# Query and key as two fp32r parts of 48 rows, two heads stacked on partitions 0 and 64, in the attention of a two-layer kernel

## The chip, the cores and the metric

The program runs on one core of one Trainium2 chip. The metric is the device time in microseconds (us) of one execution. The matrix engine is TensorE (PE in the rows; PEld is its weight load), the others are VectorE (DVE), ScalarE (ACT), GpSimd (POOL) and SyncE (SP), which only issues transfers here.

## What is computed

The reference has two layers over x of shape 4 x 1024 x 256 (batch, positions, width). The part that the change touches is the attention of the first layer:

```python
xn = _layernorm(x)
q = einsum('bld,dhe->blhe', xn, Wq)      # 16 heads of 16
k = einsum('bld,dhe->blhe', xn, Wk)
v = einsum('bld,dhe->blhe', xn, Wv)
a = einsum('bqhd,bkhd->bhqk', q, k) / Dh ** 0.5
a = where(tril, a, -inf)
a = softmax(a)
o = einsum('bhqk,bkhd->bqhd', a, v)
s = einsum('blhe,hed->bld', o, Wout)
g = _silu(mixture_of_8_experts(xn))      # router, top 2, capacity 640
x = x + s * g
```

The second layer (a linear recurrence over the positions beside a gated feed-forward block) follows and is not touched.

## The kernel before

The work is four stages, one after the other, each with one program for each engine, written out by hand and tied by semaphores.

**Projection** (`build_project`, L115 on). Layernorm, router, and then 8 chunks (`body`, two of 512 positions for each of 4 batch rows). In a chunk, `m` runs over 4 blocks: two of query, two of key, each 128 rows (8 heads) by 512 positions. For a block TensorE forms `qk` by six fp32r matmuls (`split_product`, L104), ScalarE writes its first part to `parts` (L444), VectorE the rest (L589), ScalarE the second part (`mid`, L436), GpSimd the third (L319), and SyncE stores all parts to `qk_parts` in DRAM (L277). Between the blocks VectorE runs one step of a bisection for the experts' capacities (`bit`, `limit`, `trial`, `over`, `count`, L572 to L598), whose sum over partitions TensorE forms (L375). GpSimd also makes the low part of the next chunk's input (`low_rows`, L310).

**Attention** (`build_attend`). A unit is one batch row and four heads (a quad `q`); there are 16 units. For each unit SyncE loads `qst` and `kst` from `qk_parts` (`load_term`, L758): the product of two sums of parts is taken in one matmul, by stacking the parts along the contraction: a group of 16 rows for each of the 6 pairs in `TERMS`, 96 rows of bf16. Each unit goes through the scores twice:

- *Row tiles* (`row_tile`, L873): 48 tiles of 128 queries by up to 512 keys, 12 for each head (`HALVES`, in the order of `TILES`, head by head). TensorE writes `score`, VectorE takes the maximum of each row, with the causal mask where the tile touches the diagonal (L989) and without it elsewhere (L993). There are three `score` banks; the matmul waits for `max_done` of three tiles before.
- *Turned tiles* (L918): 12 steps (`STEPS`), in each four heads, `scoreT` of 128 keys by 512, 384, 256 or 128 queries. The negated row maximum rides along as three more rows (`MAXROWS`), against rows of ones in `kst`. ScalarE applies exp (L964), GpSimd cuts the diagonal blocks (L839), and `values` (L899) multiplies with v two steps later (`LAG`): four heads of 17 output columns on partitions 0, 32, 64 and 96 of `outps`. There are three `scoreT` banks as well.

The order on TensorE is written in `slot`: for each head of the step one turned tile, then one row tile of the next unit (of the one after it from step 8 on, `FIRST_TILES`); behind the pair of head 2 the four value products of two steps before; then head 3. So each step has four row tiles. At step 9 (`TURN_MAX`) the maxima of the next unit, split into parts by VectorE at steps 7 and 8 (`split_max`, L1005 to L1020), are turned by TensorE (`turn_max`, L879), copied by ScalarE (L948) and sent by SyncE into rows 96 to 98 of `qst` (`max_rows`, L775). The first turned tile of the next unit waits for them (`max_in`). Outputs are turned at steps 3 and 7 (`turn_out`, L887) and divided by VectorE at steps 4 and 8 (`normalise`, L1026, L1029). Step 2 loads a later unit's quad.

Before the first step the 48 row tiles of unit 0 and 16 of unit 1 run alone. In the last batch row ScalarE and GpSimd also prepare the experts.

**Experts** and **the rest** (`build_experts`, `build_finish`) use fp32r matmuls in three products, as `split_product` has them.

Of the kernel before, what the change touches and what calls it, by code (L numbers as in the profile page):

```python
# [17 lines left out]
F32 = mybir.dt.float32  # L18
# [8 lines left out]
P = 128  # L27
# [10 lines left out]
PARTS = 3  # L38
# [9 lines left out]
TERMS = [(0, 0), (0, 1), (1, 0), (1, 1), (0, 2), (2, 0)]  # L48
# [31 lines left out]
def build_constants(nc, ctx, g):  # L80
# [5 lines left out]
    g.identb = sb("identb", [P, P], BF16)  # L86
    filled = ctx.enter_context(nc.semaphore("filled"))
    cut = ctx.enter_context(nc.semaphore("cut"))
    with nc.Block() as block:
        @block.gpsimd  # L90
        def _(pool):
            nc.gpsimd.memset(g.ident[:, :], 0.0).then_inc(filled, 1)
            nc.gpsimd.memset(g.identb[:, :], 0.0).then_inc(filled, 1)
            pool.wait_ge(filled, 2)
            for t in (g.ident, g.identb):
                nc.gpsimd.affine_select(out=t[:, :], in_=t[:, :], compare_op=ALU.not_equal, fill=1.0,
                                        base=0, pattern=[[-1, P]], channel_multiplier=1).then_inc(cut, 1)
            pool.wait_ge(cut, 2)
# [13 lines left out]
def build_project(nc, g, x, Wq, Wk, Wv, router_w):  # L112
# [6 lines left out]
    with ExitStack() as ctx:  # L119
# [31 lines left out]
        rest = two("rest", [P, CHUNK])  # L151
        parts = two("parts", [P, MC, PARTS, CHUNK], BF16)
# [56 lines left out]
        rest_done = sem("rest_done")  # L209
        mid_done = sem("mid_done")  # L210
# [41 lines left out]
        with nc.Block() as block:  # L252
            @block.sync
            def _(sp):
# [17 lines left out]
                for i in range(0, B):  # L272
                    for s in range(2):
                        n = i * 2 + s
                        for m in range(MC):
                            sp.wait_ge(lo_done, PRIME + n * MC + m + 1)
                            sp.dma_start(g.qk_parts[m // KC, :, (m % KC) * P:(m % KC + 1) * P, chunk(i, s)].rearrange(  # L277
                                "r p t -> p r t"), parts[s][:, m, :, :]).then_inc(stored[s], 16)
# [10 lines left out]
            def _(pool):  # L289
# [37 lines left out]
            def _(pe):  # L327
# [33 lines left out]
                def query_key(n, s, m):  # L361
                    pe.wait_ge(rest_done, PRIME + n * MC + m - 1)
# [31 lines left out]
                pe.wait_ge(rest_done, PRIME + 2 * B * MC)  # L394
# [7 lines left out]
            def _(act):  # L402
# [31 lines left out]
                def mid(n, s, m):  # L434
                    act.wait_ge(rest_done, PRIME + n * MC + m + 1)
                    nc.scalar.copy(parts[s][:, m, 1, :], rest[m % 2][:, :]).then_inc(mid_done, 1)  # L436

                def body(i, s, more):
# [3 lines left out]
                    for m in range(MC):  # L442
                        act.wait_ge(qk_done, PRIME + n * MC + m + 1)
                        nc.scalar.mul(parts[s][:, m, 0, :], qk[m % 2][:, :], DH ** -0.5 if m < KC else 1.0).then_inc(hi_done, 1)  # L444
                        if m:
                            mid(n, s, m - 1)
# [4 lines left out]
                    mid(n, s, MC - 1)  # L451
# [1517 lines left out]
```

## Time and profile before

| | |
|---|---|
| median of 3 runs | 1394.76 us (1393.32 to 1396.11) |
| profiled execution, its own time | 1390.35 us |
| its span, first to last instruction | 1388.6 us |
| mean granted TensorE clock | 0.956 of 2.4 GHz |
| busy, share of the span | PE 90%, PEld 64%, DVE 72%, ACT 50%, POOL 24% |
| projection chunks | about 57 to 164 us |
| attention | about 175 to 691 us, its steps from 231 us |
| experts and the rest | 697 us to the end |

### The profile page before, as it was taken

To read this page: it belongs to the slowest core of one execution; us is meant where nothing else is said; L and a number is where in the kernel's file an instruction comes from. 1 tells how busy PE (TensorE), PEld (TensorE's weight loads), DVE (VectorE), ACT (ScalarE), POOL (GpSimd) and SP (SyncE) were. 2 spreads that over 40 slices of the span, in tenths; PEclk is the share of its full clock that TensorE was granted. 3 is DMA by queue.
4 is the path that set the end of the run, shared out by engine and by line. 5 is a ranking of instruction groups with operands and counts; after the bars stand their busy time and mean duration, and the time that the engine had idled before them with its cause. 6 is when DMAs were issued, how large, how long until landed. Compare 5 with 4: busy or idle time off the path is not lost. (4 is left out here: it accounts for less than half of the span.)

```text
span 1388.6 us, 23173 instructions
## 1 busy us (share of the span) xinstructions
PE 1249.5 (90%) x8203; PEld 885.3 (64%) x8203; DVE 1006.1 (72%) x2607; ACT 701.1 (50%) x1462; POOL 338.7 (24%) x378
## 2 busy tenths in 40 slices
PE   6777547999999999999789999999978789999997
PEld 6666412333333333333289999999967778888887
DVE  7799967999999999988045564555633478888873
ACT  3355302777777777787644454455523433333332
POOL 1066471112111122277400000000030444444110
PEclk9999855999999999999989999999989899999999
DMA  8067798354566446621133123331220712222100
GB/s 299 2 154 177 162 157 166 51 79 63 75 85 87 67 63 84 84 66 52 56 141 129 50 92 118 130 129 39 103 99 32 219 31 62 69 69 70 37 16 31
DMA packets 119443, 128.28 MB, mean 92 GB/s; under 512 B 45140, under 2 KB 96022, under 8 KB 119328
## 3 DMA queue, kind: packets, MB, share of 16 engines
q1 hardware_dynamic: 112704, 112.37, 35.6%
q0 software_dynamic: 6144, 13.65, 3.6%
q10 hardware_dynamic: 480, 0.79, 0.4%
q8 instruction: 65, 1.06, 0.3%
q14 instruction: 50, 0.41, 0.1%
HBM read 85.08 MB, written 44.43 MB: 93 GB/s over the span
## 5 line engine op out<-in xcount | busy, mean ns | idle before, releaser
L964 ACT ACTIVATE probs<-scoreT 128x512 f32<-128x512 f32 (+3 forms) x768 | 329.1, 496 | 127.4 <-PE scoreT L918 122.0
L873 PE MATMUL score<-kst,qst 96*128 96x512 bf16 (+3 forms) x768 | 253.1, 345 | 28.8 <-DMA vst<-v_rows 22.7
L989 DVE CUSTOM_DVE_ANT_0 score<-score,queue 128x512 f32<-128x512 f32 (+3 forms) x512 | 245.4, 506 | 42.1 <-PE score L873 36.4
L918 PE MATMUL scoreT<-qst,kst 99*128 99x512 bf16 (+3 forms) x768 | 240.6, 333 | 10.1 <-issue 6.0
L918 PEld LDWEIGHTS scoreT<-qst,kst 99*128 99x128 bf16 x768 | 74.7, 99 | 189.8 <-ACT probs L964 135.1
L993 DVE TENSOR_REDUCE rowmax<-score 128x1 f32<-128x512 f32 x256 | 175.6, 686 | 6.8 <-PE score L873 6.7
L899 PE MATMUL outps<-probs,vst 128*17 128x512 f32 (+3 forms) x1536 | 161.9, 493 | 2.4 <-POOL probs L839 1.7
L839 POOL TENSOR_SCALAR_AFFINE_SELECT probs<-probs 128x512 f32<-128x512 f32 x128 | 81.9, 640 | 330.7 <-ACT probs L964 330.6
L873 PEld LDWEIGHTS score<-kst,qst 96*128 96x128 bf16 x768 | 76.1, 99 | 92.0 <-DMA vst<-v_rows 23.1
L1300 ACT CAST hhi<-hidden 128x320 fp32r<-128x320 f32 x128 | 59.0, 461 | 125.4 <-DVE hidden L1355 125.4
L1359 DVE TENSOR_TENSOR hlo<-hidden,hhi 128x320 fp32r<-128x320 f32 x128 | 65.1, 509 | 77.8 <-ACT hhi L1300 77.8
L1355 DVE TENSOR_TENSOR hidden<-act_out,ups 128x320 f32<-128x320 f32 x128 | 62.3, 487 | 62.7 <-ACT act_out L1296 40.3
L1206 POOL TENSOR_SCALAR fresh<-fresh 128x1536 f32<-128x1536 int32 x2 | 8.2, 4096 | 327.6 <-DMA fresh<-in_L_attn_Wout 327.6
L1725 ACT CAST fhhi<-fhidden 128x512 fp32r<-128x512 f32 x48 | 29.8, 621 | 86.3 <-DVE fhidden L1857 86.3
L989 DVE DVE_READ_ACCUMULATOR2_ANT rowmax<- 128x1 f32 x512 | 72.7, 142 | 0.0
L107 PE MATMUL yps<-split,fhhi 128*128 128x256 f32 x224 | 65.0, 290 | 6.8 <-DVE fhlo L1780 4.6
L1569 POOL DMA_INDIRECT answer<-answers,index x64 | 63.4, 991 | 23.5 <-issue 17.1
L819 POOL DMA_INDIRECT queues<-xn_all,slots x64 | 63.1, 986 | 15.5 <-issue 14.1
L899 PEld LDWEIGHTS outps<-probs,vst 128*17 128x17 f32 x1536 | 25.8, 95 | 62.8 <-ACT probs L964 45.8
L108 PE MATMUL yps<-split,fhlo 128*128 128x256 f32 x224 | 64.3, 287 | 0.0
L109 PE MATMUL yps<-split,fhhi 128*128 128x256 f32 x224 | 64.2, 287 | 0.0
L1296 ACT ACTIVATE act_out<-gps 128x320 f32<-128x320 f32 x128 | 55.5, 433 | 5.4 <-PE gps L109 5.4
(287 smaller groups left out, 3226.8 us busy)
## 6 DMA issues: line engine op xcount, KB each, us to landing
qk_parts<-parts SPq DMA_DIRECT2D x32, 384.0 KB, 2.7
qst<-qk_parts SPq DMA_DIRECT2D x96, 128.0 KB, 7.4
kst<-qk_parts SPq DMA_DIRECT2D x90, 128.0 KB, 7.9
fresh<-in_L_ffn_wg SPq DMA_DIRECT2D x8, 1024.0 KB, 7.1
fresh<-in_L_ffn_wu SPq DMA_DIRECT2D x8, 1024.0 KB, 9.1
raw<-in_L_ffn_wd SPq DMA_DIRECT2D x8, 1024.0 KB, 11.3
queues<-zeros SPq DMA_DIRECT2D x10, 512.0 KB, 7.1
queue<-queues SPq DMA_DIRECT2D x8, 640.0 KB, 5.1
```

The source lines that it names most:

```text
L107: nc.tensor.matmul(out, left[0], right[0], start=first, stop=False)
L108: nc.tensor.matmul(out, left[1], right[0], start=False, stop=False)
L109: return nc.tensor.matmul(out, left[0], right[1], start=False, stop=last)
L839: nc.gpsimd.affine_select(out=tile, in_=tile, compare_op=ALU.is_ge, fill=0.0, base=0, pattern=[[0, 4], [1, P]], channel_multiplier=-1).the ...
L873: nc.tensor.matmul(bank[:, 0:width], qst[q][0:STACK, h, qt * P:(qt + 1) * P], kst[q][0:STACK, h, k0:k0 + width], start=True, stop=True).th ...
L899: mm = nc.tensor.matmul(outps[32 * h:32 * h + VW, off:BANK], vst[q][:, j, h * VW:(h + 1) * VW], probs[s % 3][:, h, off:BANK], start=j == 0 ...
L918: nc.tensor.matmul(scoreT[m % NTURNED][:, off:BANK], kst[q][:, h, j * P:(j + 1) * P], qst[q][:, h, qc * BANK + off:(qc + 1) * BANK], start ...
L964: nc.scalar.activation(probs[s % 3][:, h, off:BANK], scoreT[m % NTURNED][:, off:BANK], ACT.Exp).then_inc(exp_done, 1)
L989: nc.vector.tensor_tensor_reduce(out=bank, in0=bank, in1=causal[:, BANK - width:BANK], scale=1.0, scalar=-3e38, op0=ALU.add, op1=ALU.max, ...
L993: nc.vector.tensor_reduce(top, bank, AX.X, ALU.max).then_inc(max_done, 1)
L1359: nc.vector.tensor_tensor(hlo[:, f, cols], hidden[n % 2][:, :], hhi[:, f, cols].bitcast(F32), ALU.subtract).then_inc(hlo_done, 1)
L1569: nc.gpsimd.indirect_dma_start(answer[k][s][:, t, :], None, g.answers, bass.IndirectOffsetOnAxis(ap=index[s][:, k, t:t + 1], axis=0)).then ...
```

## The change

Query and key are kept as two parts of fp32r (a 4-byte type) instead of three of bf16. `TERMS` falls to three pairs, so a head's stack has 48 rows (50 with the two rows of its maximum). Two heads share a tile: even heads lie on partitions 0 to 47, odd ones on 64 to 111. The order of heads is changed so that a turned tile and the row tile behind it lie on different halves, the row tiles are ordered by width instead of by head, and no such matmul is narrower than 256 columns (`NARROW`).

```diff
-PARTS = 3
+PARTS = 2
-TERMS = [(0, 0), (0, 1), (1, 0), (1, 1), (0, 2), (2, 0)]
+TERMS = [(0, 0), (0, 1), (1, 0)]
...
-        rest = two("rest", [P, CHUNK])
-        parts = two("parts", [P, MC, PARTS, CHUNK], BF16)
+        parts = two("parts", [P, MC, PARTS, CHUNK], F32R)
...
                 def body(i, s, more):
                     n = i * 2 + s
-                    for m in range(MC):
-                        if 1 <= m <= KC and more:
-                            low_rows(n + 1, i + s, 1 - s, m - 1)
-                        pool.wait_ge(mid_done, PRIME + n * MC + m + 1)
-                        nc.gpsimd.tensor_tensor(parts[s][:, m, 2, :], rest[m % 2][:, :], parts[s][:, m, 1, :],
-                                                ALU.subtract).then_inc(lo_done, 1)
+                    if more:
+                        for c in range(KC):
+                            low_rows(n + 1, i + s, 1 - s, c)
...
-                def mid(n, s, m):
-                    act.wait_ge(rest_done, PRIME + n * MC + m + 1)
-                    nc.scalar.copy(parts[s][:, m, 1, :], rest[m % 2][:, :]).then_inc(mid_done, 1)
...
-                        dve.wait_ge(lo_done, PRIME + n * MC + m - 1)
-                        nc.vector.scalar_tensor_tensor(out=rest[m % 2][:, :], in0=qk[m % 2][:, :],
+                        nc.vector.scalar_tensor_tensor(out=parts[s][:, m, 1, :], in0=qk[m % 2][:, :],
...
-HALVES = [(3, 0), (0, 0), (7, 0), (6, 1), (4, 0), (1, 0), (5, 0), (5, 1), (7, 1), (2, 0), (6, 0), (4, 1)]
-TILES = [(h, qt, half) for h in range(4) for qt, half in HALVES]
+HALVES = [(3, 0), (2, 0), (1, 0), (0, 0), (7, 1), (6, 1), (5, 1), (4, 1), (4, 0), (5, 0), (6, 0), (7, 0)]
+TURNED_HEADS = (0, 2, 1, 3)
+ROW_HEADS = (1, 3, 0, 2)
+TILES = [(h, qt, half) for qt, half in HALVES for h in ROW_HEADS]
+NARROW = 2 * P
+GROUP = 64
+PAIRS = 2
...
-        qst = [sb(f"qst{q}", [STACK + MAXROWS, 4, L], BF16) for q in range(QUADS)]
-        kst = [sb(f"kst{q}", [STACK + MAXROWS, 4, L], BF16) for q in range(QUADS)]
+        qst = [sb(f"qst{q}", [P, PAIRS, L], F32R) for q in range(QUADS)]
+        kst = [sb(f"kst{q}", [P, PAIRS, L], F32R) for q in range(QUADS)]
...
+        LOADS = 2 * 2 * len(TERMS) + 1
+        MAXSTEPS = 3
+
+        def rows_of(h, count):
+
+            return slice(GROUP * (h % 2), GROUP * (h % 2) + count), h // 2
...
-            eng.dma_start(st[q][n * DH:(n + 1) * DH, :, :],
...
+            for a in range(2):
+                eng.dma_start(st[q][GROUP * a + n * DH:GROUP * a + (n + 1) * DH, :, :].bitcast(F32),
...
                     for r in range(MAXROWS):
-                        sp.dma_start(qst[q][STACK + r:STACK + r + 1, :, :].rearrange("o h t -> o (h t)"),
-                                     maxturned[r * 4 * QT:(r + 1) * 4 * QT, :]).then_inc(max_in[q], 16)
+                        for a in range(2):
+                            row, first = GROUP * a + STACK + r, (2 * r + a) * PAIRS * QT
+                            sp.dma_start(qst[q][row:row + 1, :, :].rearrange("o h t -> o (h t)").bitcast(F32),
+                                         maxturned[first:first + PAIRS * QT, :].bitcast(F32)).then_inc(max_in[q], 16)
...
-                for q in range(QUADS // 2, QUADS):
-                    nc.gpsimd.memset(kst[q][STACK:STACK + MAXROWS, :, :], 1.0).then_inc(ones_set, 1)
+                nc.gpsimd.memset(ones, 1.0).then_inc(ones_set, 1)
...
-                    nc.tensor.matmul(bank[:, 0:width], qst[q][0:STACK, h, qt * P:(qt + 1) * P],
-                                     kst[q][0:STACK, h, k0:k0 + width], start=True, stop=True).then_inc(score_done, 1)
+                    wide = max(width, NARROW)
+                    part, pair = rows_of(h, STACK)
+                    nc.tensor.matmul(bank[:, 0:wide], qst[q][part, pair, qt * P:(qt + 1) * P],
+                                     kst[q][part, pair, k0:k0 + wide], start=True, stop=True).then_inc(score_done, 1)
...
-                    for h in range(4):
-                        m = 4 * s + h
+                    for n, h in enumerate(TURNED_HEADS):
+                        m = 4 * s + n
...
+                            low = min(off, BANK - NARROW)
+                            part, pair = rows_of(h, STACK + MAXROWS)
+                            nc.tensor.matmul(scoreT[m % NTURNED][:, low:BANK], kst[q][part, pair, j * P:(j + 1) * P],
+                                             qst[q][part, pair, qc * BANK + low:(qc + 1) * BANK],
...
+                act.wait_ge(ones_set, PRIME + 2)
+                for q in range(QUADS):
+                    for a in range(2):
+                        for r in range(MAXROWS):
+                            row = GROUP * a + STACK + r
+                            act.dma_start(kst[q][row:row + 1, :, :].rearrange("o h t -> o (h t)").bitcast(F32), ones).then_inc(ones_in, 16)
...
-                    if step == 3:
-                        nc.vector.tensor_copy(maxparts[:, 1, :, :], maxrest[:, :, :]).then_inc(max_step, 1)
-                    if step == 4:
-                        nc.vector.tensor_tensor(maxrest[:, :, :], maxrest[:, :, :], maxparts[:, 1, :, :],
-                                                ALU.subtract).then_inc(max_step, 1)
-                    if step == 5:
-                        nc.vector.tensor_copy(maxparts[:, 2, :, :], maxrest[:, :, :]).then_inc(max_step, 1)
```

The order on TensorE where one unit of the attention ends and the next begins (steps 11 and 0; `scoreT` is a turned tile, `score` a row tile, `outps` the value products, the numbers partitions by columns). Before:

```order
L918 MATMUL scoreT<-qst,kst 128x128 [waits exp_done]
L873 MATMUL score<-kst,qst 128x512 [waits max_done]
L899 MATMUL outps<-probs,vst 17x384 [waits mask_done,exp_done]
L899 MATMUL outps<-probs,vst 17x384 x3
L918 MATMUL scoreT<-qst,kst 128x128 [waits exp_done]
L873 MATMUL score<-kst,qst 128x384 [waits max_done]
L918 MATMUL scoreT<-qst,kst 128x512 [waits exp_done,max_in1]
L873 MATMUL score<-kst,qst 128x512 [waits max_done]
L918 MATMUL scoreT<-qst,kst 128x512 [waits exp_done]
L873 MATMUL score<-kst,qst 128x256 [waits max_done]
```

Now:

```order
L916 MATMUL scoreT<-qst,kst 128x256 [waits exp_done]
L870 MATMUL score<-kst,qst 128x256 [waits max_done]
L895 MATMUL outps<-probs,vst 17x384 [waits mask_done,exp_done]
L895 MATMUL outps<-probs,vst 17x384 x3
L916 MATMUL scoreT<-qst,kst 128x256 [waits exp_done]
L870 MATMUL score<-kst,qst 128x256 [waits max_done]
L916 MATMUL scoreT<-qst,kst 128x512 [waits exp_done,max_in1]
L870 MATMUL score<-kst,qst 128x512 [waits max_done]
L916 MATMUL scoreT<-qst,kst 128x512 [waits exp_done]
L870 MATMUL score<-kst,qst 128x512 [waits max_done]
```

The engine, the waits and the count of rows are the same; each row tile now has the width of the turned tile ahead of it, and the narrowest have 256 columns where they had 128.

GpSimd's order in the projection chunks (`split` is the low part of the next chunk's input, `parts` the third part of query and key). Before:

```order
L310 TENSOR_TENSOR split<-turned_all,split 128x512 x2
L319 TENSOR_TENSOR parts<-rest,parts 128x512
L310 TENSOR_TENSOR split<-turned_all,split 128x512
L319 TENSOR_TENSOR parts<-rest,parts 128x512
L310 TENSOR_TENSOR split<-turned_all,split 128x512
L319 TENSOR_TENSOR parts<-rest,parts 128x512 x3
```

Now:

```order
L304 ISA
L304 TENSOR_TENSOR split<-turned_all,split 128x512 [waits pxhi_done] x16
L246 UNCONDITIONAL_BRANCH
L807 UNCONDITIONAL_BRANCH [waits barrier_Pool_Activation_PE_DVE_SP_gather]
L845 MEMSET queue 128x512
```

The 32 subtractions for the third part are gone, and the two of each chunk for the next input stand together.

## Rows read from the trace of the kernel before

**Rows 1.** Busy by stretch: us, PE, PEld, DVE, ACT, POOL, clock, DMA share, GB/s

```profile
60.00:163.00 103.00, 75.28 (x411) 61.03 (x411) 95.38 (x241) 49.52 (x78) 57.10 (x46) 1.00 0.68 155
191.00:231.00 40.00, 28.66 (x66) 6.87 (x67) 32.51 (x113) 0.26 (x1) 14.80 (x16) 0.50 1.07 193
...
260.00:602.00 342.00, 339.03 (x2416) 121.92 (x2412) 315.70 (x1081) 256.62 (x615) 69.42 (x104) 1.00 0.57 78
```

**Rows 2.** Waits, 260 to 602 us: total us, times, longest us

```profile
DVE score L989 <- PE score L873: 19.8, 48, 0.5
```

**Rows 3.** Timeline of PE in the attention: start us, us, instruction

```profile
423.20 1.05 PE L899 MATMUL outps<-probs,vst 128*17 128x512 f32 x8
424.19 0.39 PE L918 MATMUL scoreT<-qst,kst 99*128 99x512 bf16 x1
424.41 0.33 PE L873 MATMUL score<-kst,qst 96*128 96x384 bf16 x1
```

**Rows 4.** Timeline of PE, second layer, fp32r of 512 columns; the last starts four later

```profile
1225.41 0.39 PE L109 MATMUL gate_bank<-xlo,split 128*128 128x512 f32 x1
...
1226.34 0.40 PE L107 MATMUL up_bank<-xhi,split 128*128 128x512 f32 x1
```

**Rows 5.** The same for 256 columns; the last starts five later

```profile
1219.81 0.28 PE L108 MATMUL yps<-split,fhlo 128*128 128x256 f32 x1
...
1220.39 0.28 PE L107 MATMUL yps<-split,fhhi 128*128 128x256 f32 x1
```

**Rows 6.** Weight loads by line and form: busy us, mean ns, idle before

```profile
L918 PEld LDWEIGHTS scoreT<-qst,kst 99*128 99x128 bf16 x768 | 74.7, 99 | 189.8 <-ACT probs L964 135.1 <-issue 22.2
...
L107 PEld LDWEIGHTS yps<-split,fhhi 128*128 128x128 f32 x224 | 44.0, 196 | 7.9 <-DVE fhlo L1780 4.8 <-DVE fhlo L1862 2.7
```

**Rows 7.** Timeline of DVE in the attention

```profile
402.04 0.33 DVE L989 CUSTOM_DVE_ANT_0 score<-score,queue 128x128 f32<-128x128 f32 x1
...
402.29 0.69 DVE L993 TENSOR_REDUCE rowmax<-score 128x1 f32<-128x512 f32 x1
...
412.85 0.69 DVE L989 CUSTOM_DVE_ANT_0 score<-score,queue 128x512 f32<-128x512 f32 x1
...
413.46 0.60 DVE L989 CUSTOM_DVE_ANT_0 score<-score,queue 128x384 f32<-128x384 f32 x1
...
413.98 0.69 DVE L993 TENSOR_REDUCE rowmax<-score 128x1 f32<-128x512 f32 x1
```

**Rows 8.** DVE by line and form, 260 to 602 us: one of three small steps

```profile
L1017 DVE TENSOR_TENSOR maxrest<-maxrest,maxparts 128x32 f32<-128x32 f32 x12 | 2.3, 192 | 0.4
```

**Rows 9.** Timeline from the turning of the maxima to the next unit's first tile

```profile
425.10 0.26 PE L879 MATMUL small<-identb,maxparts 128*96 128x128 bf16 x1
...
426.23 1.78 SPq L775 DMA_DIRECT2D qst<-maxturned  x3
...
431.42 0.38 PE L918 MATMUL scoreT<-qst,kst 99*128 99x512 bf16 x1
```

**Rows 10.** DMA issues: engine, count, KB each, median us from issue to landing

```profile
qst<-maxturned SPq DMA_DIRECT2D x48, 8.0 KB, 1.9
```

**Rows 11.** DVE in the projection, 60 to 163 us, by line and form

```profile
L596 DVE TENSOR_SCALAR bit<-bit 128x8 int32<-128x8 int32 x32 | 19.3, 602 | 0.0
...
L572 DVE TENSOR_TENSOR trial<-limit,bit 128x8 int32<-128x8 int32 x32 | 12.2, 382 | 1.1
```

**Rows 12.** Timeline of DVE and POOL in one chunk of the projection

```profile
128.82 0.16 DVE L596 TENSOR_SCALAR bit<-bit 128x8 int32<-128x8 int32 x1
...
130.92 1.17 POOL L319 TENSOR_TENSOR parts<-rest,parts 128x512 bf16<-128x512 f32 x1 [2.43 <-ACT parts L436]
...
131.28 0.84 DVE L596 TENSOR_SCALAR bit<-bit 128x8 int32<-128x8 int32 x1
...
132.05 1.29 POOL L310 TENSOR_TENSOR split<-turned_all,split 128x512 fp32r<-128x512 f32 x1
...
132.22 1.15 DVE L572 TENSOR_TENSOR trial<-limit,bit 128x8 int32<-128x8 int32 x1
```

More of the change, by code:

```diff
@@ L92, in _ @@
             nc.gpsimd.memset(g.ident[:, :], 0.0).then_inc(filled, 1)
[L93 to L98, printed above, removed]
+            pool.wait_ge(filled, 1)
+            nc.gpsimd.affine_select(out=g.ident[:, :], in_=g.ident[:, :], compare_op=ALU.not_equal, fill=1.0,
+                                    base=0, pattern=[[-1, P]], channel_multiplier=1).then_inc(cut, 1)
+            pool.wait_ge(cut, 1)
 BITS = 30
@@ L277, in _ @@
                             sp.dma_start(g.qk_parts[m // KC, :, (m % KC) * P:(m % KC + 1) * P, chunk(i, s)].rearrange(
-                                "r p t -> p r t"), parts[s][:, m, :, :]).then_inc(stored[s], 16)
+                                "r p t -> p r t"), parts[s][:, m, :, :].bitcast(F32)).then_inc(stored[s], 16)
                         sp.wait_ge(v_kept, PRIME + n + 1)
@@ L711, in build_attend @@
         small = psum("small", [P, TPC, P])
-        smallb = small[:, 0, :].bitcast(BF16)
+        turned_max = small[0:MAXROWS * 4 * QT, 0, :]
         sent = ctx.enter_context(nc.semaphore("sent"))
@@ L719, in build_attend @@
         causal = g.queue[:, 0:BANK // D, :].rearrange("p t d -> p (t d)")
+        ones = g.queue[0:PAIRS * L // P, BANK // D, 0:P]
         expert_in = [ctx.enter_context(nc.semaphore(f"expert_in{m}")) for m in range(2)]
@@ L922, in slot @@
                             row_tile(i + ahead // QUADS, i * QUADS + ahead, ahead % QUADS, tiles.pop(0))
-                        if s == TURN_MAX and h == 0 and exists(i, unit + 1):
+                        if s == TURN_MAX and n == 0 and exists(i, unit + 1):
                             turn_max(u + 1)
-                        if h == 2 and s >= LAG and exists(i, unit):
+                        if n == 2 and s >= LAG and exists(i, unit):
                             values(u, q, s - LAG)
-                        if h == 2 and s < LAG and exists(i, unit - 1):
+                        if n == 2 and s < LAG and exists(i, unit - 1):
                             values(u - 1, (unit - 1) % QUADS, NS + s - LAG)
@@ L960, in slot @@
                         act.wait_ge(pv_done, PRIME + u * NS + s - 2)
-                        for h in range(4):
-                            m = 4 * s + h
+                        for n, h in enumerate(TURNED_HEADS):
+                            m = 4 * s + n
                             act.wait_ge(scoreT_done, PRIME + u * 4 * NS + m + 1)
@@ L965, in slot @@
                                                  ACT.Exp).then_inc(exp_done, 1)
-                            if s == TURN_MAX and h == 1 and exists(i, unit + 1):
-                                act.wait_ge(max_in[unit % QUADS], PRIME + 16 * MAXROWS * (row + 1))
+                            if s == TURN_MAX and n == 1 and exists(i, unit + 1):
+                                act.wait_ge(max_in[unit % QUADS], PRIME + 32 * MAXROWS * (row + 1))
                                 copy_max(u + 1)
@@ L985, in row_tile @@
                     width = min(BANK, (qt + 1) * P - half * BANK)
-                    top, bank = rowmax[unit % 2][:, half, h, qt:qt + 1], score[t % NSCORE][:, 0:width]
+                    place = (h % 2) * PAIRS + h // 2
+                    top, bank = rowmax[unit % 2][:, half, place, qt:qt + 1], score[t % NSCORE][:, 0:width]
                     if half * BANK + width == (qt + 1) * P:
@@ L1046, in slot @@
                                 split_max(u + 1, unit + 1, step)
-                for q in range(QUADS // 2):
-                    nc.vector.memset(kst[q][STACK:STACK + MAXROWS, :, :], 1.0).then_inc(ones_set, 1)
                 nc.vector.memset(outps[:, :], 0.0).then_inc(ones_set, 1)
```

48 lines of the change are left out of this document (19 added, 29 removed).

## The prediction, made before the changed kernel had run

> **What bounds the kernel now.** I read the busy time by stretch first. Per unit of attention (342 us in [rows 1] are 12 units of 28.5 us) the modelled PE is busy 339.0 of 342 us, DVE 315.7, ACT 256.6. So the attention is TensorE's, with VectorE 8% behind it. The waits say the same: DVE waits for PE's row tiles, 19.8 us in 12 units, in 48 pieces [rows 2]. Before the steps, at 191 to 231 us, the transfers are the bound (DMA share 1.07, granted clock 0.50, the lower level of 1.2 GHz), with DVE close behind [rows 1]. In the projection DVE is busy 95.4 of 103 us, and the clock is 2.4 GHz there [rows 1]. The experts and the second layer aren't touched.
>
> **Part 1, the score matmuls alone.** A unit has 48 turned and 48 row tiles. Their widths sum to 18,432 columns each, 36,864 together, 72 times 512. In bf16 one of 512 costs 0.22 us from start to start (424.19 to 424.41 [rows 3]), so 15.8 us of the 28.5; the other 12.7 us are value products, turning and gaps, and stay. Raising the narrowest (128 columns, eight turned and eight row tiles) to 256 adds 2,048 columns: 38,912, or 76 times 512. In fp32r 512 columns cost 0.93/4 = 0.233 us [rows 4] and 256 cost 0.58/5 = 0.116 us [rows 5]. One behind the other this is 76 x 0.233 = 17.7 us. So **by itself the new type and width cost 1.9 us a unit**; fewer rows in the contraction save nothing, as the columns are what takes time.
>
> **Part 2, the halves.** What can pay is that two neighbours lie on different partition halves and so could run at once. No row here shows two matmuls on different rows of the array. The bounds: nothing overlaps (17.7 us), or pairs overlap fully (24 pairs of 512, 8 of 384, 16 of 256: 24 x 0.233 + 8 x 0.175 + 16 x 0.117 = 8.9 us). The nearest row is the value product: eight instructions of 512 columns, four heads on different column strips, take 423.20 to 424.19, 0.99 us or 0.12 each, less than the 0.22 of one stream of 512 [rows 3]. So the array does run neighbours that share no part of it, and I take overlap as the likelier. It needn't be perfect: fp32r weight loads last 196 ns where bf16 ones last 99 [rows 6], and as no fp32r matmul started sooner than 0.116 us after the last, loads that go one at a time would hold each pair at 0.233, 11.2 us. PE then needs 8.9 + 12.7 = 21.6 or 11.2 + 12.7 = 23.9 us, both under DVE's 26.3. The Trainium skill (TensorE: Matmul & The Clock Gate, section on packing small matmuls by row/col tiling) has it that operands on distinct row groups make matmuls run concurrently, with 3.07 times for four of 32 rows; no run here shows it, and by the rule the pair cost is the 8.9 us case. The same page (weight-path perf modes) says that fast weight load is off for FP32 input, which speaks against this change; the rows at 99 and 196 ns agree, and if every pair were held by it the sum would be the 11.2 us case.
>
> **Part 3, VectorE is late next.** Per unit DVE is busy 315.7/12 = 26.3 us. Three of the six small steps on the maxima go, each about 0.18 us [rows 8]: minus 0.54, so 25.8. The 16 plain and 32 masked maxima don't change in width. That is the floor of the period. Above it comes what the in-order queues lose. Both passes now have like widths in a step: steps 0, 1, 4 to 9 are heavy, steps 2, 3, 10 and 11 light. A masked maximum of 512 costs 0.61, of 384 0.52, of 128 0.25 [rows 7], of 256 some 0.35 between them. In a light pair of steps DVE needs 4 x (0.35 + 0.25) = 2.4 us, PE 8 x 0.233 for eight pairs (the weight loads one at a time), 0.99 for the value products of 512 columns [rows 3], some 0.8 for those of 384 and 0.2 of gaps, 3.9 us. DVE could idle 1.5 us twice a unit, so a period of at most 25.8 + 3.0 = 28.8. But it enters the pair with up to three filled banks, 3 x 0.52 = 1.6 us, about the gap. I take 0.7 us of loss, nearer to the floor for that reason: **26.5 us a unit**. Units with both passes run from 231 to about 651 us, 420/28.5 = 14.7 of them. Saved: 2.0 x 14.7 = 29 us. The last unit has no row tiles, so nothing to pair; its turned tiles cost 38 x (0.233 - 0.22) = 0.5 us more, hidden by ACT's exps.
>
> **Part 4, the maxima's way.** SyncE sends four rows for three, at 1.78/3 = 0.59 us an issue [rows 9]. Now the turning starts at 425.10, issues end at 428.0, and the next unit's first tile starts at 431.42 [rows 9]: with 1.9 us to land [rows 10] 1.5 us are spare. After: the fourth issue takes 0.6 of it, and the 6.3 us from 425.10 to 431.42 shrink with the unit (26.5/28.5), and more where PE runs ahead of DVE, to about 5.5. So the spare is about zero, and a few tenths of wait lie within the 0.7 above. Behind this wait PE's row tile is queued, and DVE for it.
>
> **Part 5, the projection.** Gone: ACT's second part, POOL's third (32 each), and two waits. POOL and ACT weren't the bound, but DVE shows them: `bit` takes 0.16 us alone and 0.84 while POOL's L319 runs, `trial` 1.15 while L310 runs [rows 12]. Against 0.16 each, `bit` lost 19.3 - 5.1 = 14.2 us and `trial` 12.2 - 5.1 = 7.1 [rows 11], 21 us. L310 stays, two in each of 7 chunks, now back to back; the one shown cost 1.0 us [rows 12], so 14 of them 14 us, and L319's share is the other 7. Ends: 0 (L310 collides more) and 15 (most collisions go; then the loop over PE, ACT and DVE binds). I take **6 us**. The 32 stores grow from 384 to 512 KB each (128 rows x parts x 512 x bytes), in runs of 2 KB for 1 KB; the DMA share of 0.68 [rows 1] leaves room.
>
> **Part 6, before the steps.** The loads carry the same bytes in as many transfers (13 a quad), in runs of 4 KB for 2 KB. POOL and DVE lose their fills of ones; 16 small transfers from ACT's queue take their place while ACT waits anyway. POOL's 20 early scatters start some 7 us sooner, beside the first loads. I take 0 for all this, between -4 and +4 us on a stretch of 40. The row tiles there are DVE's [rows 1]; if its cover went, 48 fp32r tiles at the lower clock would take about twice 0.233 each for 512 columns, still under DVE's 0.61.
>
> **Sum.** 29 + 6 = 35 us less than the profiled execution's 1390.35. Rounding for the maxima's way: 33 us. That execution is 4.4 us under the median of 1394.76, and against the median this is **1362 us**.
>
> **The rivals.**
> - *The halves don't overlap* (slower). Fp32r needs something of the array that both halves share, or the waits keep neighbours apart. Then a pair of 512 costs 0.47 us for 0.44. It decides as soon as a pair takes over about 0.42. A unit is 28.5 + 1.9 = 30.4: 28 us more in 14.7 units, less the 6 of the projection: 1394.8 + 22 = 1417; with some of the 1.3 us of gaps saved by the like widths, 1410. For it: no row shows row halves at once. Against it: the column strips [rows 3].
> - *They overlap, but the gain is spent in waits.* The maxima come late at each unit's start, or the light steps starve DVE: period 27.9, so 9 us, with the projection 15: 1380.
> - *The clock falls.* PE has pauses now, and at 191 to 231 us, where it is at work for a fraction of the time, the clock is at 1.2 GHz [rows 1]. In the projection it holds 2.4 GHz with PE busy 75 of 103 us [rows 1], and the attention would have as much: 21.6 to 23.9 of 26.5. If it fell, 22 us of PE work a unit would double to 44: +230 us.
> - *Nothing happens*: type and width cost what a partial overlap gives, within 3 us of 1394.8.
>
> **How the numbers follow.** Overlap as forecast 0.65, overlap spent in waits 0.08, no overlap 0.21, clock 0.03, nothing 0.03. About 0.2% (2.8 us) can be told from no change. Faster: 0.65 + 0.08 less a little = 0.72; within 0.2%: 0.04; slower: 0.24. The forecast's own range is 1340 (DVE's floor: 2.7 x 14.7 = 40, and 15 in the projection) to 1382. For 8 in 10 the range has to reach into the case without overlap: 1340 to 1417.
>
> **What would show it.** Right: pairs of a turned and a row tile that start within some ns of each other; a unit of 26 to 27 us; DVE busy 95% or more of it; `bit` shorter in the projection. Wrong: starts of neighbours 0.23 us apart at 512 columns (no overlap), PE idle at step 0 until the maxima's rows land, a clock of 0.50 between 250 and 650 us, or DVE idle over 1 us in the light steps.

## The result and the profile after

The changed kernel takes **1460.15 us** (median of four runs, 1451.91 to 1466.23) where the kernel before, run beside it, takes 1394.33: a ratio of 1.0467, with a 95% interval of 1.0411 to 1.0523. It is 66 us slower, outside the range that was given and on the other side of the forecast. The profiled execution took 1462.71 us and spans 1460.9. First the head of the changed kernel's page: the span, the busy time, and the granted clock in 40 slices.

```profile
span 1460.9 us, 23055 instructions
...
PE 1322.9 (91%) x8203; PEld 961.3 (66%) x8203; DVE 993.1 (68%) x2557; ACT 686.7 (47%) x1430; POOL 291.1 (20%) x343
...
PEclk7599656997878799798758999999989799999999
```

Slices 8 to 20 are the attention: the clock is at 7 or 8 tenths again and again, at a TensorE that is never idle for long. Busy time by stretch says more (columns as in [rows 1]): the projection, the loads ahead of the steps, the attention, one undisturbed unit in it, a bout of low clock, and the last unit, which has turned tiles alone.

```profile
60.00:163.00 103.00, 75.44 (x413) 61.82 (x413) 92.66 (x246) 33.23 (x46) 17.71 (x14) 0.93 0.85 206
191.00:231.00 40.00, 37.55 (x94) 21.16 (x95) 36.07 (x131) 5.12 (x12) 8.08 (x9) 0.50 0.91 204
260.00:602.00 342.00, 331.33 (x2078) 146.47 (x2079) 273.06 (x903) 220.45 (x527) 53.34 (x84) 0.87 0.46 68
282.16:312.56 30.40, 29.14 (x205) 13.27 (x205) 26.41 (x90) 21.37 (x52) 5.08 (x8) 1.00 0.48 72
361.00:371.40 10.40, 10.40 (x52) 4.79 (x52) 7.39 (x15) 5.95 (x13) 0.64 (x1) 0.50 0.92 124
713.51:761.27 47.76, 43.32 (x202) 14.05 (x194) 1.37 (x4) 24.89 (x61) 16.83 (x21) 0.59 0.13 38
```

Three things are to be seen beside [rows 1]. The attention's clock fell from 1.00 to 0.87. DVE, which was to become the bound, is busy 273 us of 342, less than before. And even the unit at full clock takes 30.4 us where it took 28.5: it was forecast at 26.5. A unit begins where SyncE sends the turned maxima; its timeline gives these starts, two of them here.

```profile
251.80 2.41 SPq L771 DMA_DIRECT2D qst<-maxturned  x4
282.16 2.41 SPq L771 DMA_DIRECT2D qst<-maxturned  x4
```

The same rows run to 713.51, and before from 255.18 to 659.11. With the last value products of the attention (761.27 and 690.99, by PE's timeline) and the spans of 1460.9 and 1388.6 us the 72.3 us can be split:

| stretch | before | after | difference |
|---|---|---|---|
| start to the first full unit | 255.18 | 251.80 | -3.4 |
| 14 units to the start of the last | 403.9 | 461.7 | +57.8 |
| the last unit | 31.9 | 47.8 | +15.9 |
| experts, second layer | 697.6 | 699.6 | +2.0 |

At full clock 14 units cost 14 x 1.9 = 27 us more; the other 31 us of the second line come in units of 32.4 to 35.7 us, with mean clocks of 0.76 to 0.90. The last unit runs mostly at 1.2 GHz. Before, its stretch shows

```profile
659.11:690.99 31.88, 26.57 (x200) 7.76 (x194) 1.37 (x4) 24.26 (x61) 16.96 (x21) 1.00 0.19 56
```

so the same 200 or so matmuls took 43.3 us of PE for 26.6.

What TensorE does in an undisturbed unit, by its timeline (start us, us, instruction); these answer to [rows 3]:

```profile
297.51 0.50 PE L916 MATMUL scoreT<-qst,kst 50*128 50x512 f32 x1
297.52 0.49 PE L870 MATMUL score<-kst,qst 48*128 48x512 f32 x1
297.85 0.39 PE L916 MATMUL scoreT<-qst,kst 50*128 50x512 f32 x1
297.85 0.39 PE L870 MATMUL score<-kst,qst 48*128 48x512 f32 x1
298.08 0.40 PE L916 MATMUL scoreT<-qst,kst 50*128 50x512 f32 x1
298.09 0.40 PE L870 MATMUL score<-kst,qst 48*128 48x512 f32 x1
298.41 0.63 PE L895 MATMUL outps<-probs,vst 128*17 128x256 f32 x8
...
299.33 0.41 PE L916 MATMUL scoreT<-qst,kst 50*128 50x512 f32 x1
299.59 0.49 PE L870 MATMUL score<-kst,qst 48*128 48x512 f32 x1
299.74 0.50 PE L916 MATMUL scoreT<-qst,kst 50*128 50x512 f32 x1
300.19 0.50 PE L870 MATMUL score<-kst,qst 48*128 48x512 f32 x1
```

The halves do overlap: a turned and a row tile start within 10 ns of each other, and the next pair follows 0.23 us later, which for one matmul alone is [rows 4]. The first pair behind other work takes 0.33 or 0.34. But from 299.33 on the two no longer start together: the engine is then held by the banks that ScalarE and VectorE give back, one at a time. The waits of this one unit (total us, times, longest) show both sides waiting for each other:

```profile
PEld scoreT L916 <- ACT probs L963: 10.0, 17, 0.9
ACT probs L963 <- PE scoreT L916: 8.7, 13, 1.1
DVE score L995 <- PE score L870: 3.2, 5, 0.8
```

And this is the same engine in a bout at 1.2 GHz, where eight value products take 1.84 us for the 0.99 of [rows 3]:

```profile
402.70 1.91 PE L895 MATMUL outps<-probs,vst 128*17 128x512 f32 x8
404.54 0.79 PE L916 MATMUL scoreT<-qst,kst 50*128 50x512 f32 x1
404.54 0.79 PE L870 MATMUL score<-kst,qst 48*128 48x512 f32 x1
```

In the projection (VectorE by line and form, 60 to 163 us) the waits behind GpSimd did go as sized. Beside [rows 11]:

```profile
L572 DVE SCALAR_TENSOR_TENSOR parts<-qk,parts 128x512 fp32r<-128x512 f32 x32 | 22.0, 689 | 3.7 <-ACT parts L431 3.1
...
L556 DVE TENSOR_TENSOR trial<-limit,bit 128x8 int32<-128x8 int32 x32 | 12.6, 392 | 1.1
L581 DVE TENSOR_TENSOR limit<-limit,grow 128x8 int32<-128x8 int32 x32 | 12.0, 374 | 0.0
L579 DVE TENSOR_SCALAR bit<-bit 128x8 int32<-128x8 int32 x32 | 5.5, 172 | 0.0
```

`bit` fell from 19.3 to 5.5 us, `trial` stayed, and `limit` took 12.0 for the 6.2 that it had: over the small integer steps 7.6 us less. The first loads for the attention issue at 170.2 us for 174.6, so 4.4 us of it arrive; the first full unit starts 3.4 us earlier.

### The profile page after: what moved, and what is told of

It is laid out like the page before. It is cut to its first block and busy times, and to the rows that moved or that the text cites. A ratio compares the mean times of both kernels' runs of the same rounds, so it can differ in the third digit from the quotient of the medians.

```text
span 1460.9 us, 23055 instructions
## 1 busy us (share of the span) xinstructions
PE 1322.9 (91%) x8203; PEld 961.3 (66%) x8203; DVE 993.1 (68%) x2557; ACT 686.7 (47%) x1430; POOL 291.1 (20%) x343
## 5 line engine op out<-in xcount | busy, mean ns | idle before, releaser
L870 PE MATMUL score<-kst,qst 48*128 48x512 f32 (+2 forms) x768 | 312.4, 481 | 27.7 <-DMA vst<-v_rows 23.3
L916 PE MATMUL scoreT<-qst,kst 50*128 50x512 f32 (+2 forms) x768 | 276.1, 452 | 15.5 <-ACT probs L963 15.0
L995 DVE CUSTOM_DVE_ANT_0 score<-score,queue 128x256 f32<-128x256 f32 (+3 forms) x512 | 237.2, 519 | 77.5 <-PE score L870 77.2
L916 PEld LDWEIGHTS scoreT<-qst,kst 50*128 50x128 f32 x768 | 141.5, 212 | 213.7 <-ACT probs L963 158.8
L870 PEld LDWEIGHTS score<-kst,qst 48*128 48x128 f32 x768 | 150.5, 215 | 78.5 <-DVE rowmax L995 31.4
L895 PE MATMUL outps<-probs,vst 128*17 128x512 f32 (+3 forms) x1536 | 193.1, 580 | 0.6 <-POOL probs L835 0.6
L999 DVE TENSOR_REDUCE rowmax<-score 128x1 f32<-128x512 f32 x256 | 158.2, 682 | 33.3 <-PE score L870 33.0
L895 PEld LDWEIGHTS outps<-probs,vst 128*17 128x17 f32 x1536 | 26.5, 99 | 50.7 <-ACT probs L963 23.5
```

Source lines behind the costliest of these rows:

```text
L870: nc.tensor.matmul(bank[:, 0:wide], qst[q][part, pair, qt * P:(qt + 1) * P], kst[q][part, pair, k0:k0 + wide], start=True, stop=True).then ...
L895: mm = nc.tensor.matmul(outps[32 * h:32 * h + VW, off:BANK], vst[q][:, j, h * VW:(h + 1) * VW], probs[s % 3][:, h, off:BANK], start=j == 0 ...
L916: nc.tensor.matmul(scoreT[m % NTURNED][:, low:BANK], kst[q][part, pair, j * P:(j + 1) * P], qst[q][part, pair, qc * BANK + low:(qc + 1) * ...
L995: nc.vector.tensor_tensor_reduce(out=bank, in0=bank, in1=causal[:, BANK - width:BANK], scale=1.0, scalar=-3e38, op0=ALU.add, op1=ALU.max, ...
L999: nc.vector.tensor_reduce(top, bank, AX.X, ALU.max).then_inc(max_done, 1)
```

## Experiments

The question had two parts: why the clock falls, and why a unit at full clock is 30.4 us though the pairs overlap. In what follows "unit" is the distance of two issues of the maxima at full clock, and every time is a median, with the kernel before run beside it. "Sorted" means row tiles in order of width, "mixed" the kernel before's mixture of widths in each step.

| kernel | us | ratio (95%) | unit | clock, 300 to 640 us |
|---|---|---|---|---|
| before | 1394.3 to 1395.4 | 1 | 28.5 | 0.99 |
| the change | 1460.15 | 1.047 (1.041 to 1.052) | 30.4 | 0.86 |
| e1, pairs on the same half | 1607.63 | 1.150 (1.144 to 1.155) | 31.4 | 0.62 |
| e2, before with sorted widths | 1422.30 | 1.021 (1.019 to 1.022) | 30.6 | 1.00 |
| e3, the change with mixed widths | 1445.71 | none | 28.9 | 0.85 |
| e5, the change in bf16 | 1407.68 | 1.011 (1.007 to 1.015) | 29.0 | 0.91 |
| e8, the change over the whole height | 1459.54 | 1.046 (1.044 to 1.048) | 32.1 | 1.00 |
| e9, before with two parts | 1772.52 | 1.259 (1.252 to 1.265) | 36.1; 60.6 at 1.2 GHz | 0.55 |
| e4, the change, 128 columns | 1460.16 | 1.047 (1.046 to 1.049) | 30.2 | 0.88 |
| e7, e5 with mixed widths | 1369.45 | 0.981 (0.978 to 0.983) | 27.3 | 0.96 |
| e10, e7 with 128 columns | 1371.23 | 0.983 (0.981 to 0.985) | 27.3 | 0.99 |
| e11, e8 with mixed widths | 1445.90 | 1.037 (1.034 to 1.039) | 31.2 | 1.00 |

### e1: pairs on the same half

```diff
-ROW_HEADS = (1, 3, 0, 2)
+ROW_HEADS = (0, 2, 1, 3)
```

> The changed kernel, with the row tile behind each turned tile on the same half instead of the other one, so that few neighbours can overlap. Theory HALF (a matmul that uses half of the array's rows keeps the clock down, overlap or not): the granted clock in 300 to 650 us stays at 0.92 or lower, time 1455 to 1500. Theory IDLE (overlap shortens TensorE's work, and the pauses bring the clock down): clock 1.00 there, unit near 30.4 us, time 1415 to 1430. Theory TYPE (fp32r itself): as HALF.

Measured: 1607.63 us. Its window from 500 to 740 us (columns as in [rows 1]):

```profile
500.00:740.00 240.00, 239.62 (x999) 110.02 (x999) 137.49 (x433) 110.45 (x254) 25.41 (x40) 0.50 0.30 46
```

The clock is at 1.2 GHz for the whole 240 us, with the engine busy for 239.6 of them by the profile; units there are 48.75 us.

The overlap is less, but not gone. In the order of heads 0, 2, 1, 3 the half still changes from head 3 of a step to head 0 of the next, and there two turned tiles and then two row tiles run together:

```profile
516.48 0.79 PE L916 MATMUL scoreT<-qst,kst 50*128 50x512 f32 x2
516.99 0.71 PE L870 MATMUL score<-kst,qst 48*128 48x512 f32 x2
517.63 1.05 PE L895 MATMUL outps<-probs,vst 128*17 128x256 f32 x8
```

Four tiles of 512 columns take 1.15 us; one after the other at this clock they would need 4 x 0.44, twice the 0.22 of [rows 3]. By the starts in the trace, 90 of the 192 score matmuls of two units at full clock begin within 0.06 us of another one, where it is 120 of 192 in two units of the change. So this run doesn't show what happens without overlap.

It does speak against pauses as the reason. In a unit at full clock TensorE is busy 30.75 of 31.36 us, for 29.1 of 30.4 in the change, and yet the clock falls in the next unit. The Trainium skill (TensorE: Matmul & The Clock Gate, section "HAM oscillation") explains clocks that fall by pauses between groups of matmuls; these rows don't agree, as the busier kernel is the colder one. The smaller overlap costs 1.0 us a unit at full clock (31.4 for 30.4).

### e2: the kernel before, with the order of the change

```diff
-HALVES = [(3, 0), (0, 0), (7, 0), (6, 1), (4, 0), (1, 0), (5, 0), (5, 1), (7, 1), (2, 0), (6, 0), (4, 1)]
-TILES = [(h, qt, half) for h in range(4) for qt, half in HALVES]
+HALVES = [(3, 0), (2, 0), (1, 0), (0, 0), (7, 1), (6, 1), (5, 1), (4, 1), (4, 0), (5, 0), (6, 0), (7, 0)]
+TILES = [(h, qt, half) for qt, half in HALVES for h in range(4)]
```

> The kernel before (three bf16 parts, 96 rows) with the changed kernel's order of row tiles, sorted by width. Theory ORDER (steps light on VectorE starve it, which is the 1.9 us that a unit is longer even at full clock): unit 29.5 us or more, time 1405 to 1425. Theory LATENCY (the order is harmless or helps, the 1.9 us come from 256-column minimum and weight loads that aren't hidden): unit 28.5 or less, time 1380 to 1395. Clock 1.00 in both.

Measured: 1422.30 us, 28 us slower, and a unit of 30.6 us at a clock of 1.00. Three bf16 parts, three issues of maxima, no halves: the row tiles' order alone costs 2.1 us a unit. Its waits from 300 to 640 us show where:

```profile
DVE score L989 <- PE score L873: 28.2, 56, 0.6
...
PEld score L873 <- DVE rowmax L989: 17.7, 57, 0.4
PEld small L879 <- DVE maxparts L1020: 15.0, 11, 1.4
```

In the same stretch of the kernel before these are 22.4, 5.9 and 6.6 us. So TensorE waits more for VectorE and VectorE more for TensorE. My reading is that VectorE starves in the light steps and TensorE waits for it in the heavy ones, which there lie just ahead of the turning of the maxima; so the turning comes late too, and everything behind it on TensorE's queue, as at 411.33 in this timeline:

```profile
410.03 0.33 PE L873 MATMUL score<-kst,qst 96*128 96x384 bf16 x1
411.33 0.26 PE L879 MATMUL small<-identb,maxparts 128*96 128x128 bf16 x1 [0.97 <-DVE maxparts L1020]
```

### e3: the change with mixed widths

```diff
-HALVES = [(3, 0), (2, 0), (1, 0), (0, 0), (7, 1), (6, 1), (5, 1), (4, 1), (4, 0), (5, 0), (6, 0), (7, 0)]
-TILES = [(h, qt, half) for qt, half in HALVES for h in ROW_HEADS]
+HALVES = [(3, 0), (0, 0), (7, 0), (6, 1), (4, 0), (1, 0), (5, 0), (5, 1), (7, 1), (2, 0), (6, 0), (4, 1)]
+TILES = [(h, *HALVES[4 * (s % 3) + (n + s // 3) % 4]) for s in range(12) for n, h in enumerate(ROW_HEADS)]
```

> The changed kernel with the old mixture of widths in each step, halves still alternating. ORDER: faster than the changed kernel by 1.5 us a unit or more, under 1440. LATENCY: within 10 us of 1460 or slower.

Measured: 1445.71 us, but the four executions run from 1419.44 (mean clock 0.926) to 1455.59 us (0.897), too scattered for an interval. In the profiled one (1450.03 us) the quickest units are 28.9 us, 1.5 less than in the change, but the clock is no better (0.85 for 0.86), and units of 35 to 37 us stand beside them. There the order gives back its part of the unit and nothing of the clock; how the quickest one fell is not known.

### e5: the change with bf16 parts

Query and key are held as two bf16 parts; the type of what is stored and loaded follows, at half the bytes, and the scores keep fewer bits. Two of the edit's lines:

```diff
-        parts = two("parts", [P, MC, PARTS, CHUNK], F32R)
+        parts = two("parts", [P, MC, PARTS, CHUNK], BF16)
...
-        maxturned = sb("maxturned", [MAXROWS * 4 * QT, P], F32R)
+        maxturned = sb("maxturned", [MAXROWS * 4 * QT, P], BF16)
```

> The changed kernel with the two parts in bf16 instead of fp32r (less exact scores; all instructions, widths, halves and order as in the changed kernel, half the bytes). HALF or IDLE: clock falls in the attention as in the changed kernel, 0.92 or lower, time 1440 to 1470. TYPE: clock 1.00, and with weight loads of 99 ns a unit of 27 to 28.5 us, time 1375 to 1395.

Measured: 1407.68 us; the quickest unit 28.95 us; the clock 0.91. So the type costs 1.4 us of a unit, and the low clock comes in bf16 as well. Weight loads by line and form, in the change

```profile
L916 PEld LDWEIGHTS scoreT<-qst,kst 50*128 50x128 f32 x768 | 141.5, 212 | 213.7 <-ACT probs L963 158.8 <-issue 49.7
```

and here:

```profile
L916 PEld LDWEIGHTS scoreT<-qst,kst 50*128 50x128 bf16 x768 | 61.8, 96 | 205.7 <-ACT probs L963 164.9 <-issue 32.1
```

212 ns for 96. Two such loads are longer than a pair's 0.23 us, which fits the 0.33 us between the first pair behind other work and the second; in bf16 (e7, below) it is 0.22. That the loads are what holds the first pair was not tried by itself.

### e8: the change over the whole height

Each matmul takes all the rows of its pair of heads, the other head's and the gap between them too, cleared to zero at the start; the scores are those of both heads added, which leaves the work per tile as it was but not its values. Clearing comes ahead of the loads, so the attention starts later.

```diff
-            return slice(GROUP * (h % 2), GROUP * (h % 2) + count), h // 2
+            return slice(0, GROUP + count), h // 2
```

> The changed kernel with each score matmul taken over rows 0 to 111 (turned: 0 to 113) instead of one half of 48 (50), so the whole height of the array is used and no two can overlap. It adds the two heads of a pair, so the scores are not the reference's; types, widths and order are the changed kernel's. Clearing the tiles first costs some 10 to 20 us at the start. Theory HALF (half-height matmuls keep the clock down): clock 1.00 in 300 to 650 us, unit 30.5 to 33 us with nothing overlapped, total 1440 to 1475, against 1608 for the same-half kernel. Theory TYPE (fp32r itself): clock falls as in the changed or the same-half kernel, unit over 33, total over 1500.

Measured: 1459.54 us, as the change, from quite other parts. The first maxima are sent 26.5 us later (at 241.71 for 215.16), and then:

```profile
275.00:720.00 445.00, 444.96 (x2786) 255.85 (x2786) 370.38 (x1204) 301.17 (x716) 114.42 (x154) 1.00 0.42 66
```

The clock is 1.00 for 445 us. Its timeline has the tiles one behind the other, 0.24 us apart:

```profile
399.69 0.39 PE L918 MATMUL scoreT<-qst,kst 114*128 114x512 f32 x1
399.93 0.40 PE L872 MATMUL score<-kst,qst 112*128 112x512 f32 x1
400.16 0.40 PE L918 MATMUL scoreT<-qst,kst 114*128 114x512 f32 x1
```

The type, the order and the widths are those of the change, and the clock holds. Two things differ at once, though: the tiles' height on the array, and that no two of them run together. e9 tells these apart. Without overlap the unit is 32.1 us, so overlap is worth 1.7 us a unit here.

### e9: the kernel before with two parts

Three bf16 parts become two, and six terms four: a row tile has 64 rows, half the height, a turned one 66. The scores keep fewer bits. Nothing overlaps, as all lies from partition 0 on.

```diff
-PARTS = 3
+PARTS = 2
-TERMS = [(0, 0), (0, 1), (1, 0), (1, 1), (0, 2), (2, 0)]
+TERMS = [(0, 0), (0, 1), (1, 0), (1, 1)]
```

> The kernel before with two bf16 parts for three and four pairs for six (less exact), one head to a tile: row tiles over 64 rows, which is half of the array's height, turned tiles over 66, which is more than half; old order, old widths. HALF: with half of the score matmuls half-height the clock dips now and then in 300 to 650 us (0.85 to 0.98), total 1375 to 1420. TYPE: clock 1.00, unit 28.0 to 28.5, and the start 10 us earlier: 1370 to 1385.

Measured: 1772.52 us, from 1749.00 to 1789.18 (the ratio of 1.259 is that of the two quickest), so at least 25% over the same kernel with 96 rows, though a third of the contraction is gone. A window, and two starts from its timeline:

```profile
300.00:340.00 40.00, 40.00 (x130) 8.26 (x129) 19.49 (x56) 15.97 (x33) 2.55 (x4) 0.50 0.02 4
```

```profile
400.30 0.61 PE L903 MATMUL scoreT<-qst,kst 66*128 66x512 bf16 x1
400.84 0.39 PE L858 MATMUL score<-kst,qst 64*128 64x256 bf16 x1
```

The engine is busy for 40.00 of 40 us at 1.2 GHz, with no fp32r in the scores, no stacked heads, no overlap and no new order. Units are 60.6 us at 1.2 GHz, and 43.0 where the clock averages 0.80.

But "busy" hides a second cost. A turned tile of 512 columns takes 0.54 us to its successor, where twice the 0.22 of [rows 3] is 0.44: about 0.1 us goes at each change between 66 and 64 rows. It goes at full clock too, where 512 columns take 0.32 or 0.33 us for 0.22:

```profile
892.67 0.39 PE L858 MATMUL score<-kst,qst 64*128 64x512 bf16 x1
892.99 0.39 PE L903 MATMUL scoreT<-qst,kst 66*128 66x512 bf16 x1
893.32 0.28 PE L858 MATMUL score<-kst,qst 64*128 64x256 bf16 x1
```

The one whole unit at full clock takes 36.1 us (885.46 to 921.57), for 28.9 of the same unit in the kernel before. So some 7 of the 32 us that a unit at 1.2 GHz is longer (60.6 for 28.5) are not the clock's, and the steady units alone can't say whether it falls for the rows or for these stops.

The last unit can. It has turned tiles alone, so there is no change to 64 rows and nothing overlaps, and in it tiles of 512 columns follow each other after 0.43 us (starts at 1049.48, 1049.91 and 1050.33), without a stop. From 1035 to 1075 us of its 1030.6 to about 1077:

```profile
1035.00:1075.00 40.00, 38.64 (x168) 8.73 (x164) 1.37 (x4) 22.33 (x54) 13.56 (x17) 0.50 0.13 41
```

With 66 rows the clock stays at 1.2 GHz to the end. The kernel before does the same work in its last unit with 99 rows, busy for less of the time (26.6 of 31.9 us, shown above), and holds 2.4 GHz. One difference beside the rows is left: e9 comes into this unit at 1.2 GHz, the kernel before at 2.4.

### e4 and e10: 128 columns as the narrowest

```diff
-NARROW = 2 * P
+NARROW = P
```

> The changed kernel with tiles of 128 columns left at 128 instead of widened to 256. If fp32r under 256 columns is no slower for a column, light steps shorten: 5 to 15 us faster than the changed kernel at like clock. If it costs four times as much for a column, 128 columns take 0.21 us and the time is within 10 us of it.

> The two-part bf16 kernel on alternating halves with mixed widths (measured 1369), its narrowest tiles 128 columns instead of 256. If the 256-column minimum costs anything in bf16, the unit at full clock falls from 27.3 to 26.5 to 27.2 us and the time to 1355 to 1368; if not, within 3 us of 1369. If a shorter TensorE stretch brings more half-height clock dips, it is slower: 1370 to 1385.

Measured: with fp32r the unit is 30.2 us for 30.4 and the time the same (1460.16). In bf16 with mixed widths it is 27.3 both ways, and the times are 1371.23 and 1369.45. In e10 the clock from 300 to 640 us is 0.99, as in the kernel before; it falls for 20 us from about 634, in its last unit. The wider minimum costs at most 0.2 us a unit.

### e7: halves in bf16, mixed widths

e5 with the two lines of e3.

> The two-part bf16 kernel on alternating halves (measured 1408) with the old mixture of widths. ORDER (sorting cost 2.1 us a unit in the bf16 kernel before and 1.5 or more here): unit 27 to 28 us at full clock, 15 to 30 us faster than with sorted widths: 1378 to 1393, and so at or under the kernel before. LATENCY: no faster than 1400. The clock dips in both.

Measured: **1369.45 us**, 1.9% under the kernel before, and the fastest here together with e10; it keeps fewer bits of the scores than either kernel. One unit of it, and its pairs:

```profile
320.00:347.30 27.30, 26.10 (x203) 8.34 (x201) 25.90 (x88) 21.10 (x53) 5.13 (x9) 1.00 0.20 51
```

```profile
332.13 0.39 PE L916 MATMUL scoreT<-qst,kst 50*128 50x512 bf16 x1
332.14 0.39 PE L870 MATMUL score<-kst,qst 48*128 48x512 bf16 x1
332.36 0.38 PE L916 MATMUL scoreT<-qst,kst 50*128 50x512 bf16 x1
332.36 0.27 PE L870 MATMUL score<-kst,qst 48*128 48x256 bf16 x1
```

VectorE is busy 25.9 of 27.3 us: this is the bound that the prediction expected, reached only without the new type and the new order. The clock still falls now and then (0.96 from 300 to 640 us).

### e11: the whole height with mixed widths

e8 with the two lines of e3; the scores as in e8.

> The whole-height fp32r kernel (unit 32.1 us, clock 1.00, 1460; scores of two heads added) with the old mixture of widths. If order and type are costs that add up, the unit falls by 1.5 to 2.1 us to 30.0 to 30.6 at a clock of 1.00, total 1427 to 1437. If the order only mattered on halves or in bf16, the unit stays over 31.5 and the time over 1450.

Measured: 1445.90 us and a unit of 31.2 us, above the 30.0 to 30.6 expected. The order has less to give here: 0.9 us a unit for 1.5 and 1.7 with overlap. TensorE is busy all the time in this kernel (339.2 of 340 us), which may be why.

## Why the prediction was wrong

**The pairs overlap, as forecast** (part 2). Starts 10 ns apart, pairs 0.23 us apart: the 8.9 us case for runs of pairs, the 0.33 us of the other one for each first pair. e8 against the change puts the overlap at 1.7 us a unit. The rival without overlap fell, yet the unit it forecast, 30.4 us, is the one that was measured: a coincidence, as type and order make it up and not a missing overlap.

**What failed most is the rival on the clock**, put at a chance of 0.03. It was argued from TensorE's busy share: the projection holds 2.4 GHz with 75 of 103 us busy, so the attention would. But e1 is busy for 239.6 of 240 us of its coldest stretch and e9 for 40.00 of 40, while e8, as busy, stays at 1.00, and so does the last unit of the kernel before with 26.6 of 31.9 us. The busy share doesn't tell these apart; the rows of the score matmuls do. The kernels whose score matmuls have 96 rows or more keep 0.99 or 1.00 from 300 to 640 us (before, e2, e8, e11). Those with 48 to 66 rows, about half the array's height, drop to 1.2 GHz, some of them throughout and some rarely: e9 0.55, e1 0.62, e3 0.85, the change 0.86, e4 0.88, e5 0.91, e7 0.96, and e10 no more than the kernel before until 634 us. That holds in fp32r and in bf16, with stacked heads and without (e9), in the old order and the new. Overlap isn't needed for it, by e9 and its last unit.

The low clock costs 31 us in the 14 units and some 13 in the last (47.8 us; e8 has 34.8 there at full clock), 44 us in all, not the 230 that the rival gave, as the clock comes back within a unit. In e1 it stays down for over 200 us and comes back for two stretches of some 80 and 70. The last unit was forecast 0.5 us longer for its type, hidden by ScalarE; at full clock in e8 it is 2.9 us longer (34.8 for 31.9), so that term was too small as well.

**The light steps** (part 3) were the second miss: 0.7 us of loss, on the ground that three filled banks carry VectorE over. e2 shows 2.1 us for the order alone, e3 against the change 1.5, e7 against e5 1.7. The three banks did not carry VectorE over. As I read the waits of e2, the sum left out that TensorE waits in the heavy steps for what VectorE lost in the light ones, and that the maxima are turned right behind heavy steps; the totals show more waiting on both sides, and in which steps it lies was not split. The part that was said to have a ceiling of 28.8 us went beyond it. The floor itself was right where the widths are mixed: VectorE is busy 25.8 to 25.9 us a unit in e3 and e7; in the change it is 26.4.

**The type** (parts 1 and 2) was put at 1.9 us with the width if nothing overlaps, and at nothing once VectorE is the bound. VectorE never became the bound, and the type cost 1.4 us (e5 against the change) or 1.6 (e7 against e3). The width is 0.2 of that at most. The Trainium skill (TensorE: Matmul & The Clock Gate, section on weight-path perf modes) says that fast weight load is off for FP32 input; 212 ns for 96 agree, and the 0.33 us of each first pair fits it.

Order and type together, at full clock:

| unit, us | mixed widths | sorted widths |
|---|---|---|
| bf16, halves | 27.3 (e7) | 29.0 (e5) |
| fp32r, halves | 28.9 (e3) | 30.4 (the change) |
| fp32r, whole height | 31.2 (e11) | 32.1 (e8) |

On halves the two prices add up, 1.4 to 1.7 us each. From the 28.5 of before the halves with two parts bring 1.2 us, not 2.0, the type takes 1.6 and the order 1.5.

**The projection** (part 5): the lock waits lost 7.6 us where 6 were taken for the gain, but 3 to 4 us of it reached the attention. The clock is not the reason, though the stretch reads 0.93 for 1.00. From 71 to 158 us it is 1.00 in both kernels, and the 1.00 of [rows 1] before 70 us is a record that the trace lacks: fp32r matmuls of 512 columns start 0.43 us apart there (67.15 to 69.29 us), which is the lower level. The DMA share is 0.85 for 0.68, and the stores took 4.1 us to land for 2.7; whether that ate the rest wasn't tried. **Before the steps** (part 6), taken as zero, about 1 us was lost again (4.4 us ahead at the first loads, 3.4 at the first full unit). **The maxima's way** (part 4): four issues take 2.41 us as sized, and among the waits of a unit at full clock none is for the maxima's transfer, so this term did no harm; its cover was the longer unit.

Still open is why fewer rows lower the clock. Whether it is the rows that a matmul occupies or the share of the array at work, and why e7 and e10 fall so much more rarely than e9, these runs don't tell. Zeros and real rows were not told apart either: e8 fills the height with another head's rows and a gap of zeros.

## What to carry to other kernels

A matmul made smaller in the contraction can lose more through TensorE's clock than it gains by running beside another: read the granted clock in the stretch after such a change, and set it beside a version that fills the array's height. Where engines hand each other work in order through a few banks, mix the sizes in the order; sorting them starves one engine and then the other, and cost 0.9 to 2.1 us a unit here. Make changes of type, place and order one at a time: here one of the three was worth having, and the other two hid it.

## What the runs showed of the hardware

- The granted clock stayed at 1.2 GHz with TensorE busy all the time by the profile (239.6 of 240 us in e1, 40.00 of 40 in e9), with score matmuls of 48 to 66 rows; with 112 and 114 rows it stayed at 2.4 GHz for 445 us (e8). In bf16 on halves with mixed widths it fell rarely (0.96 and 0.99 in e7 and e10).
- Matmuls on the two partition halves run at once: pairs of 512 columns every 0.23 us in fp32r and every 0.22 us in bf16. Behind other work the first fp32r pair takes 0.33 us.
- Going back and forth between 64 and 66 rows cost about 0.1 us each time, at 1.2 and at 2.4 GHz, and the profile counts it as busy (e9).
- Where GpSimd's work stretches small integer steps of VectorE, freeing one step moved part of the loss to another: `bit` lost 13.8 us, `limit` took on 5.8.
